# Patch embedding: weights prepared in four parts, column means moved into the centring matrix, layer weights loaded after the images

## The edit

`WA` is made in four parts of six chunks, two DVE operations each, and a group of piece 0 waits only for its own part. The column means are no longer subtracted from `WA`. GpSimd (POOL) folds the columns of `WA` into `folded`, DVE centres the folded sums at tick 3, PE spreads them over the partitions at tick 4, and DVE at tick 5 subtracts them, times `sums_mean`, from the matrix `cen_rest`, which multiplies the pixel-sum row at step 6 of every piece. The first layer's weights are loaded after all the images instead of after the third group, `layer_maps` moves from tick 5 to tick 20 (`GROUPS + 4`), and `place_maps` on ScalarE (ACT) from tick 6 to tick 21; PE waits for the latter at tick 22.

```diff
@@ sync
-                if g == 2:
-                    sp.dma_start(LW[:, :], d["layers"][0]).then_inc(w_layer, 16)
+            sp.dma_start(LW[:, :], d["layers"][0]).then_inc(w_layer, 16)
@@ tensor
             def embed_group(g):
                 p, k = divmod(g, GROUPS_P)
+                if p == 0:
+                    pe.wait_ge(wa_step, 2 * k + 2)
@@
-                if g == 2 * GROUPS_P:
-                    pe.wait_ge(ab_ready, 8)
@@
-            def layer_maps(i, logs, at):
+            def layer_maps(i, logs, at, second_logs):
                 pe.wait_ge(w_layer, 16 * i + 16)
-                if logs is not None:
-                    pe.wait_ge(rstd_ready[0], logs)
-                    pe.wait_ge(rstd_ready[1], logs)
+                pe.wait_ge(rstd_ready[0], logs)
+                pe.wait_ge(rstd_ready[1], second_logs)
@@
-            pe.wait_ge(wa_step, 3)
-            nc.tensor.matmul(B[7][:, 0:64], ones[:, :], SQ[:, 0, 0:64], start=True, stop=True).then_inc(colsum, 1)
-            pe.wait_ge(wa_step, 6)
@@
-                if tick == 5:
-                    layer_maps(0, None, 5)
+                if tick == 4:
+                    pe.wait_ge(wa_step, 2 * GROUPS_P + 2)
+                    nc.tensor.matmul(B[7][:, 0:64], ones[:, :], folded[:, 0, :], start=True, stop=True).then_inc(colsum, 1)
+                if tick == GROUPS + 4:
+                    layer_maps(0, 3, 1, 1)
@@
                     elif step == 6:
+                        if p == 0:
+                            pe.wait_ge(wa_step, 2 * GROUPS_P + 4)
@@
                     elif step == 14:
+                        if p == 1:
+                            pe.wait_ge(ab_ready, 8)
                         pe_variance(pe, p, 1, N)
@@ scalar
-                if tick == 6:
+                if tick == GROUPS + 5:
                     act.wait_ge(idx_ready, 1)
                     act.wait_ge(ab_psum, 1)
                     for kind in range(2):
-                        place_maps(kind, 5)
+                        place_maps(kind, 1)
@@ vector
-            nc.vector.tensor_tensor(WA, raw_w, raw_w[:, :, DIM - 1:DIM].to_broadcast([128, CHUNKS, DIM]),
-                                    ALU.subtract).then_inc(wa_step, 1)
...
-            nc.vector.tensor_reduce(SQ[:, 0, 0:64], WA.rearrange("p c f -> p f c"), AX.X, ALU.add).then_inc(wa_step, 1)
-            dve.wait_ge(colsum, 1)
...
-            nc.vector.memset(WA[:, :, DIM - 1:DIM], 1.0).then_inc(wa_step, 1)
+            nc.vector.memset(WA[:, :, DIM - 1:DIM], 1.0)
+            for k in range(GROUPS_P):
+                at = slice(PER * k, PER * k + PER)
+                spread_over = lambda v: v.to_broadcast([128, PER, DIM - 1])
+                nc.vector.tensor_tensor(WA[:, at, 0:DIM - 1], raw_w[:, at, 0:DIM - 1], spread_over(raw_w[:, at, DIM - 1:DIM]),
+                                        ALU.subtract).then_inc(wa_step, 1)
+                dve.wait_ge(wa_step, 2 * k + 1)
+                nc.vector.tensor_tensor(WA[:, at, 0:DIM - 1], WA[:, at, 0:DIM - 1], spread_over(lnp[:, 0, at].unsqueeze(2)),
+                                        ALU.mult).then_inc(wa_step, 1)
+
+            def centre_column_sums():
+                dve.wait_ge(gained, 7)
+                nc.vector.tensor_reduce(folded[:, 1, 0:1], folded[:, 0, :], AX.X, ALU.add).then_inc(wa_step, 1)
...
+            def sums_into_map():
+                dve.wait_ge(w_const, 16)
+                dve.wait_ge(colsum, 1)
...
+                nc.vector.tensor_tensor(both_halves(cen_rest), both_halves(cen_rest), part_of,
+                                        ALU.subtract).then_inc(wa_step, 1)
@@
+                if tick == 3:
+                    centre_column_sums()
+                if tick == 5:
+                    sums_into_map()
@@ gpsimd
             pool.wait_ge(gained, 2)
+            pool.wait_ge(wa_step, 2 * GROUPS_P)
+            nc.gpsimd.memset(folded[:, 0, DIM - 1:DIM], 0.0)
+            few = CHUNKS // 2
+            nc.gpsimd.tensor_tensor(folded[:, :, 0:DIM - 1], WA[:, 0:few, 0:DIM - 1], WA[:, few:CHUNKS, 0:DIM - 1],
+                                    ALU.add).then_inc(gained, 1)
...
```

More of the change, by code:

```diff
@@ L680, in build @@
         t_b1, t_wg, t_bg = topw[:, 512:520], topw[:, 520:536], topw[:, 536:552]
+        folded = NR[:, 2:4, :, :].rearrange("p q k n -> p (q k n)")[:, 0:CHUNKS // 2 * DIM] \
+            .rearrange("p (c f) -> p c f", c=CHUNKS // 2)
         raw_w = PH[:, :, :].rearrange("p m n -> p (m n)")[:, 0:CHUNKS * DIM].rearrange("p (c f) -> p c f", c=CHUNKS)
@@ L805, in layer @@
                         if p == 2 and not last_layer:
-                            layer_maps(i + 1, 4 * i + 5, 1)
+                            layer_maps(i + 1, 4 * i + 5, 1, 4 * i + 5)
                     else:
@@ new lines, in centre_column_sums @@
+            def centre_column_sums():
+                dve.wait_ge(gained, 7)
+                nc.vector.tensor_reduce(folded[:, 1, 0:1], folded[:, 0, :], AX.X, ALU.add).then_inc(wa_step, 1)
+                dve.wait_ge(wa_step, 2 * GROUPS_P + 1)
+                nc.vector.scalar_tensor_tensor(folded[:, 0, :], folded[:, 1, 0:1].to_broadcast([128, DIM]), -1.0 / DIM,
+                                               folded[:, 0, :], ALU.mult, ALU.add).then_inc(wa_step, 1)
+            def sums_into_map():
+                dve.wait_ge(w_const, 16)
+                dve.wait_ge(colsum, 1)
+                both_halves = lambda v: v.rearrange("p (k f) -> p k f", k=HALVES)
+                part_of = folded[:, 2:4, :]
+                nc.vector.tensor_tensor(part_of, both_halves(sums_mean), B[7][:, 0:64].unsqueeze(1)
+                                        .to_broadcast([128, HALVES, DIM]), ALU.mult).then_inc(wa_step, 1)
+                dve.wait_ge(wa_step, 2 * GROUPS_P + 3)
+                nc.vector.tensor_tensor(both_halves(cen_rest), both_halves(cen_rest), part_of,
+                                        ALU.subtract).then_inc(wa_step, 1)
@@ L1445, in _ @@
             pool.wait_ge(gained, 2)
+            pool.wait_ge(wa_step, 2 * GROUPS_P)
[3 more added lines that the diff above has]
+                                    ALU.add).then_inc(gained, 1)
+            for n, few in enumerate((6, 3)):
+                pool.wait_ge(gained, n + 3)
+                nc.gpsimd.tensor_tensor(folded[:, 0:few, 0:DIM - 1], folded[:, 0:few, 0:DIM - 1],
+                                        folded[:, few:2 * few, 0:DIM - 1], ALU.add).then_inc(gained, 1)
+            for n in (1, 2):
+                pool.wait_ge(gained, n + 4)
+                nc.gpsimd.tensor_tensor(folded[:, 0, 0:DIM - 1], folded[:, 0, 0:DIM - 1], folded[:, n, 0:DIM - 1],
+                                        ALU.add).then_inc(gained, 1)
             for p in range(PIECES):
@@ L1448, in _ @@
                 nc.gpsimd.tensor_scalar(zn(p, PATCHES), zn(p, PATCHES), egain, None, ALU.mult).then_inc(gained, 1)
-                pool.wait_ge(gained, p + 3)
+                pool.wait_ge(gained, p + 8)
                 nc.gpsimd.tensor_tensor(X[:, p, :, 1:T], zn(p, PATCHES),
```

## What the kernel has to compute

```python
def _ln(x, g, b):
    m = jnp.mean(x, -1, keepdims=True)
    v = jnp.mean((x - m) ** 2, -1, keepdims=True)
    return (x - m) * jax.lax.rsqrt(v + 1e-05) * g + b
# patch embedding: y is [image, 16 patches, 3072 pixels]
y = _ln(y, ln_p1_g, ln_p1_b) @ W_patch + b_patch     # W_patch: [3072, 64]
y = _ln(y, ln_p2_g, ln_p2_b)
# then cls and pos, DEPTH = 4 layers of attention and MLP, and the later blocks
```

## The kernel as it stood

| what | before |
|---|---|
| median of three runs | 678.3 us |
| profiled execution, its own time | 677.37 us |
| its span in the profile | 675.5 us |
| PE busy | 598.6 us (89%) |
| ACT / DVE / POOL busy | 397.4 / 333.8 / 174.1 us |
| images, all groups: 16 DMA issues | 1536 KB each, 11.4 us to landing |
| mean granted PE clock | 0.935 |

### Its profile

The page is one execution under the profiler, slowest core; times in us unless marked ns, Lnnn a source line. Parts: engine busy times, 40 slices in busy tenths (PEclk is TensorE's granted clock), DMA queues, the critical chain, the costliest instruction groups (busy, mean ns, idle before and its releaser), DMA issues.

```text
span 675.5 us, 21373 instructions
## 1 busy us (share of the span) xinstructions
PE 598.6 (89%) x9270; PEld 428.4 (63%) x9270; DVE 333.8 (49%) x711; ACT 397.4 (59%) x892; POOL 174.1 (26%) x238
## 2 busy tenths in 40 slices
PE   4999879988988988997688999995988989898997
PEld 3666547746756865773466877664766767675553
DVE  5567525325415513532347754678755477454200
ACT  3679646576567658657447866743354444352764
POOL 6000331202212112122531110136643265420000
PEclk9999969999999999999778999998887988788999
DMA  8999160000000000000000000000000000000000
GB/s 337 428 429 404 58 238 31 2 1 29 0 0 29 0 0 1 2 2 1 0 2 3 3 4 29 6 2 2 3 3 3 3 3 3 3 3 1 1 18 16
DMA packets 7184, 35.56 MB, mean 53 GB/s; under 512 B 3138, under 2 KB 3522, under 8 KB 4802
## 3 DMA queue, kind: packets, MB, share of 16 engines
q1 hardware_dynamic: 7106, 34.42, 12.8%
HBM read 33.86 MB, written 0.56 MB: 51 GB/s over the span
## 4 chain that ended last, share of the span: by engine, by line
PE 68%; DVE 13%; ACT 10%; issue 5%; POOL 2%; DMA 1%; DVEq 0%; SPq 0%; ACTq 0%; POOLq 0%
PE banks L421 7%; PE banks L747 7%; PE banks L407 4%; PE banks L501 4%; PE banks L267 4%; PE banks L333 4%; PE banks L300 4%; PE banks L553 3%; PE banks L271 3%; PE banks L1021 3%; PE banks L528 2%; PE banks L939 2%; PE banks L1008 2%; PE banks L387 2%; PE banks L508 2%
## 5 line engine op out<-in xcount | busy, mean ns | idle before, releaser
L381 POOL TENSOR_TENSOR ES<-ES,stats 98x272 f32<-98x272 f32 x48 | 31.8, 663 | 152.8 <-DVE stats L377 152.8
L1500 POOL TENSOR_TENSOR arena<-arena,NR 128x544 f32<-128x544 f32 x32 | 40.2, 1258 | 52.0 <-DVE NR L1320 52.0
L1100 ACT ACTIVATE arena<-arena 128x3072 f32<-128x3072 f32 x16 | 43.9, 2761 | 16.3 <-DMA arena<-in_img 11.2
L407 PEld LDWEIGHTS banks<-PH,VT 32*64 32x64 f32 x1536 | 40.4, 131 | 14.9 <-issue 12.6
L501 PE MATMUL banks<-Z,arena 64*128 64x272 f32 x256 | 46.5, 477 | 2.8 <-DVE NR L1320 2.0
L747 PE MATMUL banks<-arena,VT 128*64 128x256 f32 x384 | 46.8, 396 | 2.3 <-DVE VT L1249 2.3
L287 DVE TENSOR_TENSOR NR<-banks,NR 128x272 f32<-128x272 f32 x36 | 15.9, 442 | 65.7 <-ACT NR L283 65.4
L407 PE MATMUL banks<-PH,VT 32*64 32x68 f32 x1536 | 47.1, 224 | 0.0
L415 ACT COPY arena<-banks 128x272 f32<-128x272 f32 x96 | 32.7, 387 | 24.3 <-PE banks L407 24.1
L267 PE MATMUL banks<-X,consts 128*128 128x272 f32 x104 | 35.5, 444 | 9.5 <-POOL X L1452 6.2
L276 ACT ACTIVATE SQ<-banks 128x272 f32<-128x272 f32 x56 | 22.1, 395 | 33.8 <-PE banks L267 30.4
(11 more groups left out here) (192 smaller groups left out, 1296.8 us busy)
## 6 DMA issues: line engine op xcount, KB each, us to landing
arena<-in_img SPq DMA_DIRECT2D x16, 1536.0 KB, 11.4
arena<-in_ff_r SPq DMA_DIRECT2D x1, 2064.0 KB, 11.9
LW<-in_layers SPq DMA_DIRECT2D x4, 483.5 KB, 3.4
arena<-in_rot_w SPq DMA_DIRECT2D x1, 1216.0 KB, 7.2
PH<-in_w_patch SPq DMA_DIRECT2D x1, 768.0 KB, 3.8
arena<-in_win_w SPq DMA_DIRECT2D x1, 704.0 KB, 3.7
out<-arena SPq DMA_DIRECT2D x8, 68.0 KB
arena<-in_top_w SPq DMA_DIRECT2D x1, 512.0 KB, 3.4
```

Of the source, the lines that this page charges most:

```text
L381: nc.gpsimd.tensor_tensor(probs(p, half), probs(p, half), per_row(rc, p, half), ALU.mult).then_inc(probs_ready[p], 1)
L407: last = nc.tensor.matmul(bank(p, j % 2)[rows(half), HQ * s:HQ * s + HQ], VT[PAD * j:PAD * j + PAD, p, s, rows(half)], PH[PAD * j:PAD * j ...
L1100: nc.scalar.activation(sqi[tick % SQ_RING], img[tick % RING], ACT.Square).then_inc(img_sq, 1)
L1500: nc.gpsimd.tensor_tensor(q, q, NR[:, p].rearrange("p k (i t) -> p k i t", t=T), ALU.add).then_inc(r_done[p], 1)
```

## Timing with the edit

About level: a run takes 0.39% less time than it did.

| what | before | after |
|---|---|---|
| median | 678.16 us (20 runs, 675.60 to 683.09) | 675.45 us (20 runs, 674.02 to 680.69) |
| ratio after / before | | 0.9961, interval 0.9945 to 0.9978 |
| profiled execution, own time | 677.37 us | 676.40 us |
| its span | 675.5 us | 674.6 us |
| mean granted PE clock | 0.935 | 0.929 |

The account below looks back on a forecast made before the run. TensorE's embedding matmuls were taken to bound the stretch from the first image group at 15.71 us on. Terms 4.1 + 1.0 - 0.8 - 1.3 = 3.0 us took 678.3 to about 675.2 us, range 673.0 to 677.4.

Parts of the forecast that it names:

- Head start: First image group on TensorE: with weights in parts it starts at about 11.6 us instead of 15.71, 4.1 us gained.
- Ticks: Between image groups: map products leaving tick 5 gain 1.0 us; the new column-sum matmul at tick 4 costs about 0.8 us.
- Tail: After the image groups: products fit TensorE's 2.21 us wait; ScalarE's 2.24 us copies exceed a 1.02 us gap, about 1.3 us lost.
- unfavourable case: Early groups wait for images; the lower-clocked tail pays products and copies in full (1.0 + 2.2 us), beside 0.8 us: about 681.
- upside: First image group: TensorE ran it at half pace after idle time and no longer idles there; up to 1 us more gained.

## Looking back

### Why the prediction was right, term by term

The main cause of the gain is the head start: with the weights made in parts TensorE began the image groups at 10.98 us instead of 15.71. It is kept because neither the layer weights' load nor the products and copies of the maps stand between the groups any more. Three runs that each undid a part of the change show it. To take out when the first loads happened to arrive, the table counts from TensorE's first matmul (5.60 to 6.32 us into the execution) to the first centring behind the last image group and to the first queries of the layers.

| kernel | to the first centring, us | to the first queries, us | against before | by the repeated runs |
|---|---|---|---|---|
| before | 73.43 | 90.77 | | |
| weights in parts alone | 72.04 | 89.08 | -1.69 | -1.0 (-2.4 to +0.4) |
| moves of load and maps alone | 72.79 | 91.75 | +0.98 | +0.5 (-1.2 to +2.1) |
| weights in parts and maps moved, load early | 69.75 | 87.75 | -3.02 | -2.2 (-3.7 to -0.7) |
| the whole change | 68.39 | 87.34 | -3.43 | -2.6 (-3.7 to -1.5) |

By the repeated runs the moves alone bring nothing, the parts alone at most a part of the gain, and the kernel is clearly faster only with both. In the traces the whole is 2.7 us better than the sum of the two halves (-1.69 + 0.98 = -0.71). The last image group shows why: with the parts in place, moving the maps brought the first centring 2.29 us forward (72.04 to 69.75), and moving the load another 1.36 us (69.75 to 68.39). With the early start the first groups run at the pace of the image transfers; with only the weight load put back ahead of the fourth group, that group waited 1.04 us for its image. And ScalarE's copies between the groups, which had cost TensorE 0.11 us with the late start, made it wait 0.93 us with the early one, beside the 1.0 us of the products. These are single executions of each kernel.

Head start, forecast 4.1 us: 4.73 us in the trace, of which 0.45 is the earlier arrival of the first loads, so 4.28. The mechanism and the size were right. It also held to the end of the groups, one for one, as forecast: the lead there was 5.49 us.

Ticks, forecast 1.0 us gained by the map products that leave and 0.8 us paid for the new column-sum matmul: the lead shrank from 4.80 to 4.34 us over the new matmul (groups five and six start at 31.46 and 34.92 us before, 26.66 and 30.58 after) and grew to 5.38 us at the next group (40.19 and 34.81). So the matmul cost 0.46 us instead of 0.8, and the products were worth 1.04. Another 0.11 us came because TensorE no longer waits for squares that ScalarE's copies had delayed at that place.

Tail, forecast 1.3 us lost because ScalarE's 2.24 us of copies meet a gap of only 1.02 us: the copies cost 1.07 us, and the map products cost nothing, as forecast; they lie in TensorE's wait for X. With half of the copies on VectorE the square behind them came 1.22 us sooner, counted from the first centring, while the products stayed where they were: the delay of the square is the copies' and not the products'.

Missing from the sum was the clock in the tail; the forecast named it only in its unfavourable case. Between 82 and 101 us another 1.15 us went (the lead fell from 4.42 to 3.27 us) in two groups of matmuls that ran longer, the centring of piece 3 by 0.55 us and the queries by 0.60, while TensorE's granted clock was 0.50 from 85 to 95 us, against 0.54 and then 0.77 before. Together: 5.49 - 1.07 - 1.15 = 3.27 us in the trace at 101 us, and 2.82 without the 0.45 of chance, where 3.0 was forecast. That it comes so close is in part luck: the other terms measured would make 4.0 us, and the unforeseen clock takes back what the cheaper matmul, the cheaper copies and the larger head start add. What the clock takes also changes from execution to execution: with the weight load put back the same tail took 18.00 us instead of 18.95. The repeated runs give 2.6 us, and 3.0 lies in their interval. (The forecast's 675.2 us is its 3.0 us off 678.2; off the 678.3 that it names it would be 675.3.)

Also missing was the worth of loading the layer weights behind the images, which the forecast did not price. It said that the images come faster than the groups are multiplied; that held with the later start, but after the change ScalarE's squares waited for images 14 times, 19.4 us in all, instead of 3 times and 11.2 us. The forecast's unfavourable case was early groups that wait for images and a tail that pays for everything, about 681 us. Its first half is what happens when the weight load is left ahead of the fourth group (1.04 us of waiting there), and even then the kernel was 2.2 us faster than before.

That TensorE would escape its slow first group because it no longer idles in front of it, forecast as an upside of up to 1 us, did not come true. TensorE now goes straight from its shift matmuls to the first group, and the 24 weight loads of that group still took 4.68 us (10.95 to 15.63), against 4.75 before (15.71 to 20.46). So the idle time is not what made that group slow; what did stays open. The first two groups together took 7.49 us instead of 7.79.

### What to carry to other kernels

Where the first use of a prepared operand needs only part of it, prepare it in parts and move whatever needs the whole to a place that is reached later: the most that this gives is the time between the first input's arrival and the old start (here 4.7 us, of which 2.6 reached the end). Then look at what limits the new start: here it was the transfers and ScalarE's squares, and an early load and copies that had been almost free were not free any more. Work that is moved into a tail without other work is paid there as far as it does not fit into an engine's idle gap; look at each engine that it touches: the products fitted in TensorE's gap, the copies did not fit in ScalarE's, and an idle VectorE could take half of them.

### What was unexpected of the hardware

The same tail ran at different clocks. In the kernel after, TensorE waited 1.38 us for the square and 2.11 us for X, and its granted clock was 0.50 (1.2 GHz) from 85 to 95 us; the centring matmul of 128x272 for piece 2 took 1.28 us. With only the weight load put back, the waits were 1.39 and 2.12 us, the clock was 0.75 from 85 to 90 us, and that matmul took 0.72 us; the tail was 0.95 us shorter. With half of the copies on VectorE TensorE was busy for 2.63 of the 5 us from 80 to 85 (1.51 after the change), and the clock was 0.93 in the next 5 us. The clock fell in the tail of all six kernels, also of the one before, which has no copies there. These are single executions of each, and no run held the waits fixed and changed the clock: what sets the moment of the fall is not shown.

At the start the clock column does not tell what the rows do: it reads 1.00 from 10 to 15 us after the change, but in the first group two weight loads follow each other every 0.43 us up to 14.45 us, and from 15.63 us on 24 take 2.38 us, about half the time for each.

GpSimd's folding, off the path, slows its neighbour and is slowed by it. While it added 128x378 (from 14.00 us, 2.39 us) and then 128x189 (0.92 us), VectorE's 128x512 addition took 1.37 us, and 0.69 in the next group, where GpSimd was idle; GpSimd's own 128x756 addition just before, with VectorE idle for most of it, took 1.80 us. The Trainium skill, SBUF — State Buffer, "Summary: rules for kernel authors", says that where a VectorE operation has two SBUF inputs and a GpSimd operation reads SBUF, the second one to issue is blocked until the first has finished; these lengths agree.

The images moved at 428 to 436 GB/s from 10 to 50 us (in stretches of 10 us). The Trainium skill, HBM Reference, "Specifications (TRN2)", gives about 425 GB/s for a core that streams alone; this trace lies 1 to 3% above it.
